# A recommendation tower: second layer-1-ahead step one unit later, one more load buffer per operand, a semaphore of its own for each second copy, and unit 0's left operand loaded from ScalarE's queue

## The edit

- `SWITCH` goes from 7 to 8, on VectorE, TensorE and ScalarE alike.
- The stores of units 9, 12 and 13 move to earlier places in ScalarE's order.
- `ax`, `rx` and `x0i` have 5, 4 and 5 buffers in place of 4, 3 and 4.
- The second copy of a store has a semaphore of its own (`stored_again`). SyncE loads the first two parts of `rx` and the three of `ax` once the first copy is in, and the third part of `rx`, which alone reads what the second copy wrote, behind them. The warm-up matmuls of TensorE wait for the first copy only.
- The left operand of unit 0 is loaded from ScalarE's queue, beside SyncE's loads of the right one.
- In the last layer the two first matmuls stand ahead of both second ones, and the second half of the output lies at partition 64 of its bank.

```diff
-SWITCH = 7
+SWITCH = 8
...
-EARLY_STORES = {0: 3, 1: 4, 3: 6, 7: 10, 8: 11, 9: 12, 10: 13}
-MID_STORES = {4: 7, 5: 8, 6: 9}
-LATE_STORES = {1: 5, 10: 14, 11: 15, 12: 16, 13: 17, 14: 18}
+EARLY_STORES = {0: 3, 1: 4, 3: 6, 6: 9, 7: 10, 8: 11}
+MID_STORES = {4: 7, 5: 8}
+LATE_STORES = {1: 5, 8: 12, 9: 13, 10: 14, 11: 15, 12: 16, 13: 17, 14: 18}
...
-AXB, RXB, X0B = 4, 3, 4
+AXB, RXB, X0B = 5, 4, 5
...
-            eng.dma_start(dst[:, I], src[:, 0]).then_inc(stored[u], 16)
+            eng.dma_start(dst[:, I], src[:, 0]).then_inc(stored_again[u], 16)
+
+        def load_by_u(eng, u, i):
+
+            m = SIZES[u] * D
+            src = rows_of(u)[i * U:(i + 1) * U].rearrange("(a u) n -> a u n", a=1)
+            eng.dma_start(ax[:, u % AXB, i * m:(i + 1) * m], src.to_broadcast([V, U, m])).then_inc(ax_in[u % AXB], 16)
...
-                sp.wait_ge(stored[u], 32)
+                sp.wait_ge(stored[u], 16)
                 if u >= RXB:
                     sp.wait_ge(z1_done, u - RXB + 1)
-                for i in range(I):
-                    by_v(i)
+                by_v(0)
+                by_v(1)
                 if u >= AXB:
                     sp.wait_ge(z2_done, products(u - AXB, I - 1))
-                for i in range(I):
-                    by_u(i)
+                if u > 0:
+                    for i in range(I):
+                        load_by_u(sp, u, i)
+                sp.wait_ge(stored_again[u], 16)
+                by_v(2)
...
-            pe.wait_ge(stored[0], 32)
+            pe.wait_ge(stored[0], 16)
...
-            for c, y_ps in enumerate((ps7[0:1, 0:HALF], ring[0:1, 0, 0:HALF])):
-                nc.tensor.matmul(y_ps, wt3_sb[:, 0:1], h2[:, 0, c * HALF:(c + 1) * HALF], start=True, stop=False)
+            y_ps = (ps7[0:1, 0:HALF], ring[H:H + 1, 0, 0:HALF])
+            for c in range(2):
+                nc.tensor.matmul(y_ps[c], wt3_sb[:, 0:1], h2[:, 0, c * HALF:(c + 1) * HALF], start=True, stop=False)
+            for c in range(2):
                 pe.wait_ge(h2_ready_v, c + 1)
-                nc.tensor.matmul(y_ps, wt3_sb[:, 1:2], h2[:, 1, c * HALF:(c + 1) * HALF],
+                nc.tensor.matmul(y_ps[c], wt3_sb[:, 1:2], h2[:, 1, c * HALF:(c + 1) * HALF],
                                  start=False, stop=True).then_inc(y_done[c], 1)
...
-            for u in range(FIRST_STORES):
+            store(act, 0)
+            act.wait_ge(stored[0], 16)
+            for i in range(I):
+                load_by_u(act, 0, i)
+            for u in range(1, FIRST_STORES):
                 store(act, u)
```

More of the change, by code:

```diff
@@ L109, in dlrm_tower @@
         stored = [sem("stored_%d" % u) for u in range(UNITS)]
+        stored_again = [sem("stored_again_%d" % u) for u in range(UNITS)]
         ax_in = [sem("ax_in_%d" % b) for b in range(AXB)]
@@ L285, in _ @@
             dve.wait_ge(y_done[1], 1)
-            nc.vector.tensor_copy(y_sb[:, HALF:B], ring[0:1, 0, 0:HALF]).then_inc(y_ready, 1)
+            nc.vector.tensor_copy(y_sb[:, HALF:B], ring[H:H + 1, 0, 0:HALF]).then_inc(y_ready, 1)
         @block.tensor
```

## The program it belongs to

```python
e = jnp.stack([tbl_0[ids[:, 0]], ..., tbl_23[ids[:, 23]]], axis=1)    # (512, 24, 16)
X0 = Xk = e
for W in (W0, W1, W2):                                                # 64 outputs each
    Wr = W.reshape(24, H_prev, 64)
    Xk = jnp.einsum('bfd,bhd,fho->bod', X0, Xk, Wr)
    outs.append(Xk.sum(axis=2))
z = jnp.concatenate(outs, axis=1)                                     # (512, 192)
h = jnp.concatenate([z, dense_ctx], axis=1)                           # (512, 208)
h = jnp.maximum(h @ W_top1 + b_top1, 0.0)                             # (512, 512)
h = jnp.maximum(h @ W_top2 + b_top2, 0.0)                             # (512, 256)
y = h @ W_top3                                                        # (512, 1)
```

## Baseline

| | |
|---|---|
| time, median of 3 (lowest to highest) | 205.56 us (205.31 to 205.95) |
| profiled execution: its time, its span | 205.65 us, 203.8 us |
| TensorE matmul busy | 180.1 us, 88% |
| VectorE busy | 146.2 us, 72% |
| GpSimd busy (gathers) | 103.0 us, 51% |
| ScalarE busy | 67.5 us, 33% |
| DMA | 30.70 MB, mean 151 GB/s |
| mean granted clock of TensorE, share of full | 0.992 |

### One profiled run, no edit

The page is one execution under the profiler, slowest core; times in us unless marked ns, Lnnn a source line. Parts: engine busy times, 40 slices in busy tenths (PEclk is TensorE's granted clock), DMA queues, the critical chain, the costliest instruction groups (busy, mean ns, idle before and its releaser), DMA issues.

```text
span 203.8 us, 4710 instructions
## 1 busy us (share of the span) xinstructions
PE 180.1 (88%) x1905; PEld 125.2 (61%) x1905; DVE 146.2 (72%) x111; ACT 67.5 (33%) x237; POOL 103.0 (51%) x100
## 2 busy tenths in 40 slices
PE   0098997999978894999999999999999998999995
PEld 0076776877554652666667676666767665676662
DVE  1003888878687956999999999999999978710311
ACT  3000324554414250151615435252452524530310
POOL 3777778777878787787887778740000000000000
PEclk9999999999999998799999999999999999999999
DMA  4366767686899399494959958696679400000000
GB/s 111 77 149 159 196 156 171 152 229 186 197 244 235 61 269 296 75 263 98 263 106 272 248 126 244 181 251 165 175 204 286 167 3 5 0 0 3 0 0 0
DMA packets 33991, 30.70 MB, mean 151 GB/s; under 512 B 14769, under 2 KB 23345, under 8 KB 33970
## 3 DMA queue, kind: packets, MB, share of 16 engines
q1 hardware_dynamic: 20562, 28.56, 50.2%
q0 software_dynamic: 3072, 0.79, 5.0%
q10 hardware_dynamic: 10336, 1.05, 4.1%
HBM read 29.34 MB, written 1.05 MB: 149 GB/s over the span
## 4 chain that ended last, share of the span: by engine, by line
PE 56%; POOL 24%; issue 8%; DMA 6%; DVE 3%; SPq 1%; ACT 1%; ACTq 0%
PE x_ps L321 27%; POOL emb L205 24%; PE x_ps L297 6%; PE ring L309 5%; PE ps L355 5%; PE x_ps L414 3%; DVE z L233 2%; PE ps L341 2%; DMA x_rows<-emb 2%; PE ring L369 2%; PE x_ps L433 2%; DMA emb<-table,idx_sb 2%; DMA ax<-x_rows 2%; DMA ids_sb<-ids 1%; PE ring L426 1%
## 5 line engine op out<-in xcount | busy, mean ns | idle before, releaser
L205 POOL DMA_INDIRECT emb<-table,idx_sb x96 | 102.8, 1071 | 31.8 <-issue 28.9
L233 DVE TENSOR_TENSOR z<-ring,ax 128x2048 f32<-128x2048 f32 (+1 forms) x57 | 108.5, 1947 | 13.3 <-PE ring L309 13.3
L321 PE MATMUL x_ps<-z,w_sb 128*64 128x256 f32 (+1 forms) x912 | 95.0, 350 | 5.7 <-DVE z L233 4.0
L321 PEld LDWEIGHTS x_ps<-z,w_sb 128*64 128x64 f32 x912 | 59.5, 137 | 32.1 <-issue 9.0
L219 DVE TENSOR_TENSOR z<-ax,rx 128x1536 f32<-128x1536 f32 (+1 forms) x19 | 28.5, 1500 | 18.0 <-DMA ax<-x_rows 12.5
L482 ACT ACTIVATE bd<-ps,mask_sb 128x96 f32<-128x96 f32 (+1 forms) x152 | 36.9, 429 | 4.9 <-issue 4.9
L450 ACT ACTIVATE x_sb<-x_ps 128x256 f32<-128x256 f32 (+1 forms) x38 | 13.7, 361 | 54.0 <-PE x_ps L297 47.4
L297 PE MATMUL x_ps<-z,w_sb 128*64 128x256 f32 (+1 forms) x228 | 25.2, 357 | 3.7 <-DVE z L219 3.6
L297 PEld LDWEIGHTS x_ps<-z,w_sb 128*64 128x64 f32 x228 | 15.2, 139 | 10.9 <-DVE z L219 5.6
L450 ACT ACTIVATE g_sb<-ps 128x416 f32<-128x416 f32 (+1 forms) x19 | 8.8, 463 | 39.1 <-PE ps L355 37.0
L309 PE MATMUL ring<-x_sb,sel_sb 32*128 32x256 f32 (+1 forms) x304 | 19.3, 367 | 1.4 <-ACT x_sb L450 0.8
(11 more groups left out here) (43 smaller groups left out, 50.9 us busy)
## 6 DMA issues: line engine op xcount, KB each, us to landing
rx<-x_rows SPq DMA_DIRECT2D x39, 256.0 KB
ax<-x_rows SPq DMA_DIRECT2D x39, 256.0 KB
rx<-x_rows SPq DMA_DIRECT2D x18, 128.0 KB
ax<-x_rows SPq DMA_DIRECT2D x18, 128.0 KB
emb<-table,idx_sb POOLq DMA_INDIRECT x96, 3.1
w_sb<-w SPq DMA_DIRECT2D x2, 384.0 KB, 4.5
x_rows<-emb ACTq DMA_DIRECT2D x13, 48.0 KB, 3.8
x0i<-x_rows SPq DMA_DIRECT2D x13, 48.0 KB
```

Of the source, the lines that this page charges most:

```text
L205: nc.gpsimd.indirect_dma_start(out=emb[:, g, :], out_offset=None, in_=table[:, :], in_offset=bass.IndirectOffsetOnAxis(ap=idx_sb[:, g:g + ...
L233: nc.vector.tensor_tensor(z2[:, u % 2, i, 0:J * n * D].rearrange("p (j s n) -> p j s n", j=J, s=2), right[:, :, :, 0:n // 2 * D], left, AL ...
L321: mm = nc.tensor.matmul(x2_ps[s * H:(s + 1) * H, 0:ns], w1_sb[:, i, j], z2[:, u % 2, i, at], start=(i == 0 and j == 0), stop=(i == I - 1 a ...
```

## Measured

Change in run time: -1.1%.

| | before | after |
|---|---|---|
| time of the profiled execution, its span | 205.65, 203.8 us | 203.40, 201.6 us |
| ratio of the times, 95% interval | | 0.9888 (0.9859 to 0.9918) |
| TensorE matmul busy | 180.1 us | 178.4 us |
| mean granted clock of TensorE | 0.992 | 1.000 |

The change makes the kernel about 2.3 us faster (1.12% of 205.72 us, the median of four executions before). The executions after were 203.35, 203.40, 207.72 and 209.05 us. The last two lie more than 1.5% above the fastest and are left out of the ratio, as such executions of every kernel here are, and since no trace of them was kept, what they lost isn't known.

What follows compares the result with a forecast made beforehand. TensorE, never pausing from about 82.6 us, was taken as the bound, so earlier savings reach the end. Unit 8 (3.3), start (0.4) and small waits (0.4) sum to 4.1 us: 205.56 to about 201.5 us, range 200.0 to 203.8.

Steps and rivals of the forecast that it cites:

- The step that failed: From about 82.6 us TensorE never pauses, so savings ahead of that reach the end; later buffers or earlier loads buy nothing.
- Unit 8: VectorE's 3.97 us wait before layer 1 of unit 9 goes; layer 2 of unit 8 begins near 75.6 us: 3.3 us.
- The extra 0.5 us for TensorE: At unit 8, TensorE avoids most of a 2.61 us pause and the slow twelve matmuls after it: 0.5 us.
- The start: Unit 0's left operand comes some 2 us earlier, but only the warm-up matmuls' own earlier start counts: about 0.4 us.
- Loads on the first copy alone and the small waits: Loads beginning on the first copy alone take about 0.4 us out of small waits between units 6 and 8.
- The last layer: The reordered last layer, at the kernel's end, is worth about nothing.
- The other side: Stores moved forward make ScalarE wait for gathers inside units 6, 8 and 9: about 206.5 us; slower given 0.03.

## Afterwards

### Why the prediction was right in direction and nearly twice too large in size

**The main cause.** Moving the second layer-1-ahead step from unit 7 to unit 8 takes VectorE's wait of 3.97 us for the loads of unit 9 off the path. After it VectorE and TensorE run ahead until they meet the next thing that hadn't moved: the gathers of units 11 to 13, without which neither the store and the loads of a unit nor ScalarE, whose order holds the store, can go on. GpSimd issued the last gather of unit 11 at 74.34 us before and at 74.53 us after, and they had landed only at 81.28 and 81.99 us, when the store of unit 11 was issued. So a lead of 4.1 us at unit 9 shrank to 1.65 us at unit 11, and the kernel became 2.3 us faster (ratio 0.9888), not 4.1. With the gathers of units 11 to 18 left out and all loads, stores and arithmetic kept, the changed kernel took 201.27 and 201.74 us, TensorE was busy 37.38 of 37.40 us where it had paused 2.67 us, and the last output copy came 2.34 us earlier. That is the missing part. The run takes away the landing of the gathers, ScalarE's waits for it and the gathers' own traffic together, and doesn't tell them apart.

**The step that failed** is that all that the change saves ahead of 82.6 us should reach the end. It read TensorE at 37.40 us busy of 37.40 from 82.6 to 120 us as proof that TensorE alone set the pace. That window shows only that TensorE was never late in that schedule, not that its inputs were early. Layer 1 of unit 11 ran at 95.74 us before with no wait; in the kernel after, with everything earlier, it still could not run before 94.23 us, since its loads landed then. The slack, the time by which the loads were early, was 1.5 us between these two traces, and a gain of 4 us ran into it. The figure is no constant: with the switch alone, or all but the switch, layer 1 of unit 11 ran at 93.28 and 92.16 us with no wait. The lead was cut elsewhere there, by two waits of VectorE of about 1.5 us at units 10 and 13 in the first, and by a pause of TensorE of 0.70 us for a copy of ScalarE in the second. With the switch alone the kernel took 202.78 to 203.70 us (ratio 0.9886), with all but the switch 202.85 to 203.41 us (0.9885), and with both 203.35 and 203.40 us: either alone gains as much as both together.

**Luck.** The time fell into the forecast range of 200.0 to 203.8 us near its slow end, and not by the forecast's terms alone. What the forecast counted on gave 1.65 us of its 4.1, and 0.65 us came from the last layer, which it put at nothing.

**Unit 8**, forecast at 3.3 us: the mechanism was right. Layer 2 of unit 8 began at 74.46 us, 1.1 us ahead of the forecast 75.6, and 1.05 us of that came from the units before it; its third piece ended at 82.81 us against 86.82, and the lead at unit 9 was 4.08 us. The extra 0.5 us for TensorE was there too: the twelve matmuls behind the pause went from 2.44 to 1.49 us. The wait itself isn't constant, though: with nothing changed but the last layer it was 1.93 us in the trace kept, where the kernel before had 3.97.

**The start**, forecast at 0.4 us: 0.06 us. Layer 1 of unit 0 came 1.08 us earlier through ScalarE's queue. The warm-up matmuls were rightly named as what holds it, but their own earlier start bought nothing here: they began at 10.10 us in place of 10.47 and took 7.45 us in place of 7.05. Why they took longer isn't known; the spread over the traces kept is 6.01 to 7.45 us. The page "DMA: Bandwidth & Descriptors" of the Trainium skill says, under "Issuing engines are not separate DMA queues", that a second issuing engine saves only the time of initiating. By that rule, the trace agrees: three loads took 1.89 us to issue, and 1.08 us was gained, part of it by the issue on the first copy, 0.37 us earlier (9.98 us against 10.35).

**Loads on the first copy alone and the small waits**, forecast at 0.4 us: the lead at unit 7 is 1.05 us, and most of it is the wait of 0.71 us before layer 1 of unit 7 at 60.50 us, which is gone. That the edit did this isn't shown. With the switch alone, so without this edit, the wait is gone too and layer 2 of unit 7 begins at 65.14 us (65.81 before, 64.76 after); with all but the switch, so with the edit, it begins at 65.49 us.

**The last layer**, forecast at nothing: 0.65 us in both traces that have it. Before, the four groups of two matmuls ran one after another from 199.91 to 201.80 us; with the halves at partitions 0 and 64 they overlap. The page "TensorE: Matmul & The Clock Gate" of the Trainium skill, section "Part 3: Packing small matmuls — row/col tiling", says that matmuls of few columns at different tile positions run at the same time in one array. The trace agrees: the pair of first matmuls starts 0.01 us apart. The new order of the matmuls and the new place of the output weren't measured apart.

**The other side**, stores moved forward that make ScalarE wait for gathers in front of copies: it happened, at the size of a term and not of the whole. ScalarE stood 3.08 us before it built `bd` for unit 9, and all of TensorE's 2.67 us of pauses end on its copies. Those of 0.51 and 1.49 us stand behind the stores of units 12 and 13, which the change moved ahead of these copies; VectorE's products alone would have allowed TensorE to go on at once in the first case and after about 0.75 us in the second, so an estimate from this trace gives the new places some 1.2 us of the pauses. What the old places would have cost through later loads isn't in that estimate, and how much of the 2.4 us is due to the new places isn't settled. With them put back the kernel took 201.84 to 209.19 us (ratio to before 0.9872, 0.9780 to 0.9964), which doesn't separate it from the whole change; with the late stores moved to SyncE, ScalarE's waits for them went and the kernel was slower than before (1.0100), as the loads then came late unit after unit. The trace of the kernel after shows both paths, ScalarE's order and the loads, within 0.7 us of each other at unit 10. Each is also seen without the other: with all but the switch the lead fell by 0.75 us at unit 10 with no wait for loads, and with the stores on SyncE only the loads were late.

**What stays open.** With only the last layer changed the time fell by 1.0 to 2.6 us, of which the edit explains 0.65. The landing of gathers and stores shifts between builds and executions by amounts of the same size, so single terms under about 1 us can't be read from times here, and from one pair of traces only with care.

### What to carry to other kernels

An engine that is always busy is the bottleneck only as long as its inputs are early: before a gain upstream is counted in full, read for the next few stages when the inputs had landed, not only that nobody waited. Where a chain of gathers, stores and loads runs only a little ahead of its consumers, its slack caps what rescheduling them can give, and two fixes of the same stall can share that cap. A wait for a transfer put into an in-order engine also holds whatever stands behind it, so an earlier place in the order isn't an earlier transfer.

### What the runs showed of the hardware

A gather's landing is far from constant. In the kernel after, the last gather of units 10, 11, 12 and 13 was issued at 66.08, 74.53, 82.99 and 90.93 us, and the unit's store, which waited for it, went out 2.4, 7.5, 2.3 and 5.0 us later. The DMA share between was 0.15, 1.00, 0.32 and 0.97. For unit 11 alone the same distance was 6.9 us in the kernel before, 3.0 us with only the switch changed and 4.5 us with all but the switch, at DMA shares of 1.06, 0.45 and 0.83. In these rows a gather lands late when the other transfers keep the DMA engines busy; no run here varied that by itself.

The granted clock fell after a pause of TensorE. In the kernel before, a pause of 2.61 us up to 79.95 us was followed by these windows (same columns as above):

```profile
80.00:82.00 2.00, 2.00 (x12) 1.02 (x12) 2.00 (x2) 0.00 (x0) 1.66 (x2) 0.60 1.07 308
82.00:84.00 2.00, 1.82 (x10) 1.00 (x10) 2.00 (x2) 0.39 (x1) 1.43 (x2) 0.55 0.57 110
84.00:86.00 2.00, 2.00 (x32) 1.63 (x28) 2.00 (x2) 0.15 (x1) 1.41 (x2) 1.00 0.10 9
```

The means of 0.60 and 0.55 say that it spent most of these 4 us at the lower of its two levels, 1.2 GHz. In the kernel after the longest pause in the units is 1.49 us, and the clock stays at 1.00.
